# A two-branch transformer layer with FP4-rounded weights and activations: rounding in five passes, transposes moved to DMA, and the MLP stages fused

**Profiler page.** How to read it: one execution, slowest core, us unless ns; L and a number is a source line. 1 busy time by engine, 2 the same in 40 slices (tenths; PEclk the granted TensorE clock), 3 DMA queues, 4 the chain that set the end, 5 groups by cost and what they waited for, 6 DMA issues and landing times.

```text
span 7139.5 us, 58299 instructions; the slowest of 8 cores (7062.0 to 7139.5 us)
## 1 busy us (share of the span) xinstructions
PE 2700.8 (38%) x10905; PEld 1144.1 (16%) x11098; DVE 3880.3 (54%) x8760; ACT 2051.6 (29%) x4067; POOL 3.2 (0%) x13
## 2 busy tenths in 40 slices
PE   0066446643214033375003555522222322222299
PEld 0022122211101011132001222211111111111043
DVE  0500330033676866524886777667777777777522
ACT  0133223321222222221223333323333333333211
POOL 0000000000000000000000000000000000000000
PEclk9988678866556566677556667755555555555598
DMA  8500010013111110000113222221101110111254
GB/s 100 144 22 24 31 46 23 19 40 77 36 40 34 37 35 32 31 24 26 49 37 93 88 88 88 84 64 41 41 28 41 41 40 29 41 41 41 71 177 172
DMA packets 227699, 396.08 MB, mean 55 GB/s; under 512 B 147861, under 2 KB 147989, under 8 KB 217626
## 3 DMA queue, kind: packets, MB, share of 16 engines
q1 hardware_dynamic: 226778, 375.57, 16.2%
q0 software_dynamic: 576, 16.78, 2.1%
HBM read 246.44 MB, written 145.33 MB: 55 GB/s over the span
## 4 chain that ended last, share of the span: by engine, by line
PE 31%; issue 25%; DVE 20%; ACT 12%; DMA 6%; SPq 5%; DVEq 1%; ACTq 0%
PE ups L1121 5%; PE gps L1067 5%; PE kvg_ps L394 4%; PE d_ps L1219 4%; PE c1ps L911 3%; SPq L195 2%; PE c2ps L939 2%; DMA xqu<-xqT_h 2%; PE q_ps L443 2%; PE prA L588 2%; DVE gld L1133 1%; DMA winw<-L_ffn_w_up 1%; PE xp4t L1153 1%; DMA winw<-L_ffn_w_gate 1%; DMA xa<-x 1%
## 5 line engine op out<-in xcount | busy, mean ns | idle before, releaser
L1153 PE MATMUL xp4t<-ident_b,hq 128*128 128x128 bf16 x704 | 179.1, 262 | 1308.4 <-ACT hqf L1159 1259.9
L1121 PE MATMUL ups<-wquT,xqu 128*128 128x512 bf16 (+1 forms) x1504 | 381.8, 424 | 240.8 <-DMA xqu<-xqT_h 207.6
L363 DVE SCALAR_TENSOR_TENSOR xn<-xn,rstd_all,rep_s 128x1024 bf16<-128x1024 f32 x32 | 41.1, 1285 | 689.7 <-ACT xn L352 689.7
L1133 DVE TENSOR_TENSOR gld<-gld,up 128x2816 f32<-128x2816 f32 x32 | 98.9, 3092 | 562.0 <-ACT up L1130 562.0
L891 PE MATMUL xp2t<-ident_b,xn 128*128 128x128 bf16 x256 | 64.5, 265 | 875.2 <-DVE xn L879 664.0
L1067 PE MATMUL gps<-wqgT,xqf 128*128 128x512 bf16 (+1 forms) x1504 | 372.1, 416 | 31.6 <-ACT xqf L1056 31.6
L1049 PE MATMUL xp3t<-ident_b,xq 128*128 128x128 bf16 x256 | 67.8, 265 | 825.2 <-DVE xq L729 796.0
L1219 PE MATMUL d_ps<-wqdT,hln 128*128 128x512 bf16 x1379 | 334.2, 405 | 59.8 <-DMA hln<-hqT_h 51.9
L690 ACT ACTIVATE qb_sgn<-qb_u 128x704 f32<-128x704 f32 x128 | 101.1, 790 | 838.9 <-DVE qb_u L683 838.1
L394 PE MATMUL kvg_ps<-qkvT,fmsup 128*128 128x512 bf16 x992 | 302.6, 470 | 29.7 <-ACT fmsup L378 25.0
L911 PE MATMUL c1ps<-fm,conv1T 128*128 128x512 bf16 x1000 | 264.5, 431 | 104.5 <-ACT hddf L920 96.6
(11 more groups left out here) (243 smaller groups left out, 6743.2 us busy)
## 6 DMA issues: line engine op xcount, KB each, us to landing
xa<-x SPq DMA_DIRECT2D x160, 512.0 KB, 3.7
gate_h<-gate SPq DMA_DIRECT2D x32, 1408.0 KB, 5.7
gld<-gate_h SPq DMA_DIRECT2D x32, 1408.0 KB, 7.0
hqT_h<-hqf SPq DMA_DIRECT2D x32, 704.0 KB, 3.8
hln<-hqT_h SPq DMA_DIRECT2D x32, 704.0 KB, 5.4
out<-otl SPq DMA_DIRECT2D x32, 512.0 KB, 3.0
winw<-L_ffn_w_gate SPq DMA_DIRECT2D x22, 512.0 KB, 3.6
winw<-L_ffn_w_up SPq DMA_DIRECT2D x22, 512.0 KB, 3.9
```

The source lines that it names most:

```text
L1121: S.add("pe", lambda pe, b=b, ic=ic, cgo=cgo, cgw=cgw, cgi=cgi: pe.matmul(u_ps[cgi % 4][:, 0:cgw], xqu[b][:, P * ic:P * (ic + 1)], wquT[:, ...
L1133: S.add("v", lambda v, b=b: v.tensor_tensor(gld[b][:], gld[b][:], up_t[b][:], op.mult), waits=["a2_g%d" % t, "a2_ue%d_5" % t], inc="V", ev ...
L1153: S.add("pe", lambda pe, b=b, ic=ic: pe.transpose(xp4_ps[ic % 2], hq[b][:, P * ic:P * (ic + 1)], ident_b[:]), waits=tw, inc="PE", ev="a2_t ...
```

**Timings so far.**

- time, median of 3 runs: 7168.35 us (7108.07 to 7231.71)
- profiled execution, span of the slowest core: 7139.5 us
- spans of all cores: 7062.0 to 7139.5 us
- PE (TensorE matmul) busy: 2700.8 us (38%), 10905 instructions
- DVE (VectorE) busy: 3880.3 us (54%), 8760 instructions
- ACT (ScalarE) busy: 2051.6 us (29%), 4067 instructions
- POOL (GpSimd) busy: 3.2 us
- DMA: 396.08 MB, mean 55 GB/s

**Reference program.**

```python
def fp4_quant_dequant(x):                 # blocks of 16 along the last dim
    xb = x.reshape(shape[:-1] + (shape[-1] // 16, 16))
    scale = maximum(max(abs(xb), axis=-1, keepdims=True) / 6.0, 1e-12)
    xn = xb / scale
    idx = searchsorted([0.25, 0.75, 1.25, 1.75, 2.5, 3.5, 5.0], abs(xn))
    return ([0, 0.5, 1, 1.5, 2, 3, 4, 6][idx] * sign(xn) * scale).reshape(shape)
def fp4_linear(x, w):
    return einsum('bsk,nk->bsn', fp4_quant_dequant(x), fp4_quant_dequant(w))
def attn_and_mlp(x):                      # 16 heads of 64
    q, k, v = split(rmsnorm(x, scale1) @ qkv_w.T)          # qkv_w 3072 x 1024
    q, k = exp(-0.5 * q * q), exp(-0.5 * k * k)
    kv = einsum('bhnd,bhne->bhde', k, v)
    z = 1.0 / (einsum('bhnd,bhd->bhn', q, k.sum(2)) + 1e-6)
    x = x + gamma * (einsum('bhnd,bhde,bhn->bhne', q, kv, z) @ proj_w.T + proj_b)
    h = gelu(rmsnorm(x, scale2) @ conv1_w.T + conv1_b)     # conv1_w 2048 x 1024
    return x + gamma * (h @ conv2_w.T + conv2_b)
xn = layernorm(x)                         # x: 16 x 2048 x 1024 float32
s = attn_and_mlp(xn)
h = silu(fp4_linear(xn, w_gate)) * fp4_linear(xn, w_up)    # both weights 2816 x 1024
g = silu(fp4_linear(h, w_down))                            # 1024 x 2816
out = x + s * g
```

**Modification.** The program is rewritten. The rounding has five full-width VectorE passes (block maximum, scaling, and three passes that add and subtract a large constant), a native reciprocal, and one absolute value on ScalarE, which is queued after the first VectorE step of the next task. The second half of one task is laid between the steps of the next. Activations are transposed by DMA, and the attention branch's weights arrive transposed from the host, with the scales folded into them as they are cast. The rounding of weights and of 23 of the 32 input tiles is pumped, by a time credit, between the matmul groups of the attention and MLP stages; the q groups are spread over the tiles that follow. Attention, projection and MLP run in one loop over eight groups of four tiles. Gate, up, the product's rounding and down run in one last loop with all three weights in SBUF, the down product one tile behind. Small per-row operations, bias additions and some weight casts are on GpSimd.

```diff
-            S.add("v", lambda v: v.tensor_tensor(u2, u, u, op.mult),
-                  waits=[e("u")], inc="V", ev=e("u2"))
-            yield
-            S.add("sc", lambda sc: sc.activation(sgn, u, AF.Sign),
-                  waits=[e("u")], inc="SC", ev=e("sgn"))
-            yield
-            S.add("sc", lambda sc: sc.activation(s5, u2, AF.Sign, bias=thrB[:, 0:1]),
-                  waits=[e("u2"), "thrB"], inc="SC", ev=e("s5"))
-            yield
-            S.add("sc", lambda sc: sc.activation(s6, u2, AF.Sign, bias=thrB[:, 1:2]),
-                  inc="SC", ev=e("s6"))
-            yield
-            S.add("sc", lambda sc: sc.activation(s7, u2, AF.Sign, bias=thrB[:, 2:3]),
-                  waits=[e("sgn")], inc="SC", ev=e("s7"))
-            yield
-            S.add("v", lambda v: v.tensor_scalar(tA, u2, 0.0625, None, op.is_gt),
-                  waits=[e("u2")], inc="V", ev=e("tA1"))
-            yield
-            S.add("v", lambda v: v.scalar_tensor_tensor(tB, u2, 0.5625, tA, op.is_gt, op.add),
-                  waits=[e("tA1")], inc="V", ev=e("tB1"))
-            yield
-            S.add("v", lambda v: v.scalar_tensor_tensor(tA, u2, 1.5625, tB, op.is_gt, op.add),
-                  waits=[e("tB1")], inc="V", ev=e("tA2"))
-            yield
-            S.add("v", lambda v: v.scalar_tensor_tensor(tB, u2, 3.0625, tA, op.is_gt, op.add),
-                  waits=[e("tA2")], inc="V", ev=e("tB2"))
-            yield
-            S.add("v", lambda v: v.tensor_tensor(s5, s5, s6, op.add),
-                  waits=[e("s5"), e("s6")], inc="V", ev=e("sadd"))
-            yield
-            S.add("v", lambda v: v.scalar_tensor_tensor(s6, s5, 0.5, s7, op.mult, op.add),
-                  waits=[e("s7"), e("sadd")], inc="V", ev=e("smul"))
-            yield
-            S.add("v", lambda v: v.scalar_tensor_tensor(tA, tB, 0.5, s6, op.mult, op.add),
-                  waits=[e("smul")], inc="V", ev=e("tA3"))
-            yield
-            sb_ = sca.rearrange("p nb -> p nb ()").broadcast_to([P, nb, 16])
-            S.add("v", lambda v: v.tensor_tensor(
-                tB.rearrange("p (nb b) -> p nb b", b=16),
-                sgn.rearrange("p (nb b) -> p nb b", b=16), sb_, op.mult),
-                waits=[e("sgn"), e("tA3")], inc="V", ev=e("tBs"))
-            yield
-            S.add("v", lambda v: v.scalar_tensor_tensor(dst_ap, tA, 2.0, tB, op.add, op.mult),
-                  waits=[e("tBs")], inc="V", ev=done_ev)
...
+        def stage1(k, W, first, src_ev):
+            nb = W // 16
+            y = xf[k % 3][:, 0:W]
+            am, sc_, rc = (z[k % 2][:, 0:nb] for z in (q_am, q_sc, q_rc))
+            if first is not None:
+                first()
+                yield 1250
+            S.add("v", lambda v: v.tensor_reduce(am, blk(y), AX, op.max,
+                                                 apply_absolute_value=True),
+                  waits=[src_ev, opt("q_nq%d" % (k - 3))], ev="q_am%d" % k)
+            yield W * 1.06 + 160
+            S.add("v", lambda v: v.tensor_scalar(sc_, am, 1.0 / 6.0, 1e-12, op.mult, op.max),
+                  waits=["q_am%d" % k, opt("q_out%d" % (k - 2))], ev="q_sc%d" % k)
+            yield 200
+            S.add("v", lambda v: v.reciprocal(rc, sc_), waits=["q_sc%d" % k], ev="q_rc%d" % k)
+            yield 700
+            S.add("v", lambda v: v.scalar_tensor_tensor(blk(y), blk(y), TIE, bc(rc, nb),
+                                                        op.mult, op.mult),
+                  waits=["q_rc%d" % k], ev="q_y%d" % k)
+            yield W * 1.06 + 160
+        def coarse(k, W):
+            S.add("sc", lambda s: s.activation(gam[k % 2][:, 0:W], xf[k % 3][:, 0:W], AF.Abs,
+                                               scale=BIG),
+                  waits=["q_y%d" % k, opt("q_out%d" % (k - 2))], ev="q_g%d" % k)
+        def stage2(k, W, dst, dst_free, post):
+            nb = W // 16
+            y = xf[k % 3][:, 0:W]
+            sc_ = q_sc[k % 2][:, 0:nb]
+            gm_ = gam[k % 2][:, 0:W]
+            S.add("v", lambda v: v.scalar_tensor_tensor(y, gm_, FLOOR, y, op.max, op.add),
+                  waits=["q_g%d" % k, "q_y%d" % k], ev="q_t%d" % k)
+            yield W * 1.06 + 160
+            S.add("v", lambda v: v.scalar_tensor_tensor(gm_, gm_, FLOOR, y, op.max, op.subtract),
+                  waits=["q_t%d" % k], ev="q_nq%d" % k)
+            yield W * 1.06 + 160
+            S.add("v", lambda v: v.scalar_tensor_tensor(blk(dst), blk(gm_), -1.0, bc(sc_, nb),
+                                                        op.mult, op.mult),
+                  waits=["q_nq%d" % k] + list(dst_free), ev="q_out%d" % k)
+            post(k)
+            yield W * 1.06 + 160
+        def period(a, b, mid):
+            a = list_steps(a)
+            b = list_steps(b)
+            for n, who in enumerate("aabababa" if a.n == 5 else "aababab"):
+                src = a if who == "a" else b
+                if n == 1:
+                    mid()
+                c = src.step()
+                if c:
+                    yield c
+            for src in (a, b):
+                while True:
+                    c = src.step()
+                    if c is None:
+                        break
+                    yield c
...
+        def both(cur, prev):
+            a = b = None
+            if cur is not None:
+                k = cur["k"]
+                a = (5 if "first" in cur else 4,
+                     stage1(k, cur["W"], cur.get("first"), cur["ev"]))
+            if prev is not None:
+                k = prev["k"]
+                if "post" in prev:
+                    dst, post = prev["dst"], prev["post"]
+                    free = [opt(e) for e in prev["free"]]
+                else:
+                    dst, free = ob[k % 2][:, 0:prev["W"]], [opt("q_st%d" % (k - 2))]
+                    post = stored(prev)
+                b = (3, stage2(k, prev["W"], dst, free, post))
+            def mid():
+                if prev is not None:
+                    coarse(prev["k"], prev["W"])
+            for c in period(a, b, mid):
+                yield c
...
+        def pump(ns):
+            if pump_it[0] is None:
+                pump_it[0] = stream()
+            credit[0] += ns
+            while credit[0] > 0:
+                c = next(pump_it[0], None)
+                if c is None:
+                    credit[0] = 0.0
+                    return False
+                credit[0] -= c
+            return True
...
+        def turn(t):
+            c = t % 8
+            S.add("sc", lambda s: s.activation(xn1_of(t)[:], x_of(t)[:], AF.Identity,
+                                               scale=vr[t % 4][:, 0:1], bias=m1_r[:, c:c + 1]),
+                  waits=["mrs%d" % t, "x%d" % t, opt("xn1T%d" % (t - 2))], ev="xn1_%d" % t)
+            S.add("sy", lambda s: s.dma_start_transpose(out=xn1T[:, c, :, :], in_=xn1_of(t)[:]),
+                  waits=["xn1_%d" % t, opt("kv%d_3" % (t - 8)), opt("q%d_7" % (t // 4 - 2))],
+                  inc="XT%d" % (t % 4), ev="xn1T%d" % t)
...
+        def kv_group(t, gi):
+            b = t % 2
+            n = ngroup[0]
+            ngroup[0] += 1
+            bk = bank(3 + n % 3)
             for ic in range(8):
...
+        QS = {0: {1: 3, 2: 4, 3: 5}, 1: {1: 6, 3: 7}}
+        zero_acc(0)
+        for t in range(4):
+            kv_group(t, 0)
+            kv_group(t, 1)
+        nw = 0
+        for t in range(NT):
+            for gi in range(4):
+                if t < 4 and gi < 2:
+                    continue
+                kv_group(t, gi)
+                if t >= 4:
+                    pump(PA[0])
+                if t >= 4 and gi in QS.get(t % 4, {}):
+                    q_group(t // 4 - 1, QS[t % 4][gi])
+                    pump(PA[2])
+                if t < 2:
+                    continue
+                if gi == 2 and t + 2 < NT:
+                    turn(t + 2)
+                    if t + 4 < NT:
+                        load_x(t + 4)
+                if gi == 3 and t + 3 < NT:
+                    stats(t + 3)
...
+            if t % 4 == 3 and t < NT - 1:
+                for qc in range(3):
+                    q_group(t // 4, qc)
+                    pump(PA[2])
...
+        for s in range(NS):
+            nxt = s + 1 < NS
+            if s + 1 == NS:
+                for e in wd_ev:
+                    need_task(e)
+                load_xqT(0)
+                load_xqT(1)
+            for oc in range(16):
+                conv1(s, oc)
+                if nxt and oc in (2, 4, 6, 8):
+                    prep_xc(4 * (s + 1) + (oc - 2) // 2)
+                pump(PC[0])
+                if nxt and oc in (1, 3, 5, 7):
+                    attn(4 * (s + 1) + oc // 2)
+                    attn_z(4 * (s + 1) + oc // 2)
+                    if oc == 7 and s + 2 < NS:
+                        load_phq(s + 2)
+                    if oc == 7 and s + 2 == NS:
+                        up_block(2, ["at31"])
```

(158 more changed lines are left out.)

1680 lines of the change are left out of this document (622 added, 1058 removed).

**Effect.** New time over old: 0.3215, so faster.

The kernel takes 2,302.98 us (median of 5 runs, 2,294.84 to 2,393.77) against 7,168.35 us: 0.3215 of the time before, 95% interval 0.3191 to 0.3238. The profiled execution has a span of 2,293.3 us.

A forecast was written before the change was run, and what follows sets the result against it. VectorE's rounding chain was taken to bound the kernel before, TensorE the one after: 2,040 us of TensorE + 90 start + 60 change of weights and tail + about 230 mutual waits = 2,420 us, range 2,220 to 2,800 us.

The forecast's parts named there:

- VectorE's chain of rounding bounds the kernel before: Up stage before the change: VectorE busy 1,495 of 2,000 us, TensorE only 526, and weights rounded with nothing else to do.
- VectorE will have 1,730 us: Whole kernel after: rounding 1,300 us plus some 430 us of other VectorE work, against 3,880 us.
- The fit of 1.04 ns an element and 0.155 us fixed: VectorE rounding passes: cost from 0.889 us over 704 elements and 0.689 us over 512; five passes make 990 + 150 us.
- The estimate for scale and reciprocal: VectorE in each of 196 rounding tasks: an estimated 0.8 us a task without a profile row, 155 us in all.
- ScalarE, put at 1,000 us: Whole kernel after: about 1,000 us of ScalarE work, by 0.882 us per 704 elements, and no bound.
- TensorE will have 2,040 us and becomes the bound: Whole kernel after: 8,320 matmuls make 2,000 us, small ones 40 us; TensorE binds if VectorE's work lies beside it in every stage.
- 0.240 us a matmul: Time per 512-column matmul, from 1,187 matmuls in 284.5 us in the old down stage at clock 0.92.
- 1,472 transposes: Number of TensorE transposes in the kernel before that the change was to remove.
- the start (90): Beginning of the new kernel: 90 us before the first weights are cast, added to TensorE's time.
- the change of weights and the tail (60): New kernel's change of weights and its tail: 60 us added to TensorE's time.
- waits (230): New kernel: about 230 us in which VectorE and TensorE wait for each other.
- the DMA transposes take 4.1 us for 8 blocks and 6.5 us for 22: Activation transposes in the new kernel: these costs each, taken from the profile, with issue a tile ahead.

**Why the prediction was right.**

**What made the kernel faster, first.** Two causes, shown by running each without the other. With the five-pass rounding alone in the old stages the kernel took 5,662 us; with the new layout alone, VectorE loaded with about as much rounding time as before, 4,449 us; with both, 2,303 us against 7,168. The layout is the larger part (3,359 us once the rounding is cheap), and the rounding is worth more in the new layout (2,146 us, of which some 200 may be due to a load that was made a little too heavy) than in the old (1,500 us). "The layout" is everything but the rounding: the order, the fused stages, the transposes by DMA, no statistics stage, fewer bytes through DRAM, small operations on GpSimd. Only three parts of it were run apart. DMA transposes alone in the old stages, issued from ScalarE's queue, took the time from 5,662 to 5,584 us. Putting the down product of a tile right behind its own rounding in the new kernel, which also ends the laying of a tile's last rounding beside the next tile's, cost 431 us, and taking the weights' and inputs' rounding out from between the matmul groups cost 396 us. So order is the largest cause found within the layout; the other 2,450 us or so of its 3,359 were not taken apart.

**Predicted: VectorE's chain of rounding bounds the kernel before.** Right as to the up stage and the weights, incomplete as to the rest. When VectorE's work in the up stage fell from 1,536 to 675 us with the new rounding alone, the stage fell from 2,080 to 1,410 us; the MLP stage with the rounding of the weights fell from 2,029 to 1,317 us. The attention stages, with the statistics, took 1,775 us before and 1,783 us with the new rounding: no rounding is in them. They take 490 us in the new kernel, without the projection and the product of the queries. In the old ones TensorE was busy 766 of 1,419 us:

```profile
356.00:1775.00 1419.00, 765.94 (x3275) 317.60 (x3331) 272.83 (x478) 429.85 (x928) 0.00 (x0) 0.76 0.12 36
```

It waited 246 us for VectorE's normalized tile and 242 us for the attention's result, 32 times each, once a tile. So both were waits on one tile's chain, which the prediction had not counted.

**Predicted: VectorE will have 1,730 us.** Measured 1,655. The fit of 1.04 ns an element and 0.155 us fixed gave 1.22 us for a pass over 1,024 elements, and the scaling pass took 1.216. The estimate for scale and reciprocal was 0.8 us; the reciprocal of 64 values takes 0.544 us and the scale 0.19 us where nothing disturbs it. ScalarE, put at 1,000 us, has 787 and is no bound.

**Predicted: TensorE will have 2,040 us and becomes the bound, if VectorE's work lies beside it in every stage.** It had 1,941. The term was 0.240 us a matmul, from the old down stage at clock 0.92; in the last loop the clock is 1.00 over 200 us, the whole stretch is matmuls, and each takes 0.216 us (44 in 9.50 us). I also counted 1,472 transposes where there were 1,728, which enters nothing in the sum. TensorE is the bound in the last loop, where it is busy 939 of 995 us. In attention (383 of 460 us) and MLP (615 of 805 us) the work doesn't lie beside it as smoothly as the credits were to arrange. With all but one pass of the rounding left out the kernel took 1,964 us, 340 less: by the profiles 245 us of that is TensorE's idle time and 88 us its busy time, at the lower clock.

The clock goes with how busy TensorE is. In the old up stage, busy a quarter of the time, the granted clock was 0.57, near the lower of its two levels, 1.2 GHz; where the weights were rounded in one piece it was 0.50 over the 550 us in which TensorE stood still; in the last loop, where it never stops, it is 1.00, 2.4 GHz. The Trainium skill, "TensorE: Matmul & The Clock Gate", section "What's actually happening", gives these two levels and makes them depend on how busy the engine was before. The traces agree, with 0.50 and 1.00. The same page, section "Step-by-step: what each phase is for", gives 216 ns from one 512-column matmul to the next at full clock; by the last loop, 0.216 us, that agrees too.

**Predicted: some 380 us for the start (90), the change of weights and the tail (60) and waits (230).** Measured 2,293 - 1,941 = 352 us. TensorE's idle time was 26 us before its first matmul with weights at 30.5 us, 77 us in attention, 190 in MLP and 59 in the last loop with the change of weights and the tail. So the waits of the two first stages, 267 us, were more than the 230, and the start was a third of what it was put at: the two errors partly cancel, and that is luck. With the rounding left out 107 us remain, so some 245 of the 352 hang on the rounding.

**Predicted: the DMA transposes take 4.1 us for 8 blocks and 6.5 us for 22, and are issued a tile ahead.** Measured 3.0 to 3.2 us from issue to landing for most of them. In the new kernel TensorE waits 47 us in all for the transposed product, and 354 us when the down product isn't a tile behind.

**So the number, 2,420 us, was 5% high.** Of the 127 us above the profiled span, 99 are TensorE's busy time and 28 the rest. A matmul took 0.216 us at full clock and not 0.240, which alone would make 200 us; the lower clock in attention and MLP (0.93 and 0.89) took about half of that back. That the clock of the old down stage, 0.92, came so near the new kernel's mean, 0.93, is luck: no row before showed what it would be.

**What stays open.** Most of the layout's gain, as said above: how much of the 1,290 us between the attention stages comes from order, how much from dropping the statistics pass, and how much only from the projection's having moved to the next stage, was not run apart, nor was the fusing of the stages without their loads and stores. The late place of the absolute value and the spreading of the q groups were not taken back by themselves. VectorE's idle time that ends with the absolute value, 332 us in all, says that this step is often the last on its chain; only 9 us of it lie in the 200 us of the last loop in which TensorE never stops.

**What to carry to other kernels.**

Cutting the work of the busiest engine pays in full only where no other engine's turn then opens a gap (here 1,500 us came of 1,908): look at each stage for waits that occur once per tile and last as long as another engine's part of it, and put one tile of lag or another stage's work in there. Look also at what stands ahead in the queue of the engine that is waited for: in the old up stage the copies or DMA transposes of a rounded tile stood behind the next tile's rounding in ScalarE's queue. A transpose moved off TensorE gained next to nothing while that chain stayed serial. In the new kernel the DMA transposes are hidden by the lag; what TensorE transposes would have cost there was not run. When two engines are both above 70% in the profile, run once with one of them relieved: here that gave 340 us, which the busy shares don't tell.

**What the hardware showed that was not expected.**

VectorE's passes with two inputs in SBUF stretch while GpSimd works on a tile. The duration of one pass (min/median/max ns) in the kernel after:

```profile
L241 DVE SCALAR_TENSOR_TENSOR xf<-gam,xf x196: 947/1222/3426, 77.1 to 2273.0; 128x1024 f32<-128x1024 bf16 x156, 128x768 f32<-128x768 bf16 x40
...
L215 DVE TENSOR_REDUCE q_am<-xf x196: 940/1212/1222, 72.2 to 2269.0; 128x64 f32<-128x1024 f32 x156, 128x48 f32<-128x768 f32 x40
...
L219 DVE TENSOR_SCALAR q_sc<-q_am x196: 141/190/2216, 73.5 to 2270.0; 128x64 f32<-128x64 f32 x156, 128x48 f32<-128x48 f32 x40
```

and with the rounding in one piece, where it doesn't run beside GpSimd's passes:

```profile
L241 DVE SCALAR_TENSOR_TENSOR xf<-gam,xf x196: 947/1222/1227, 378.0 to 2678.8; 128x1024 f32<-128x1024 bf16 x156, 128x768 f32<-128x768 bf16 x40
```

The pass with two tiles as inputs (L241) goes up to 3.4 us and the block maximum with a single one (L215) never over 1.22. Within the kernel after itself, 163 of the 196 passes of L241 have no GpSimd instruction beside them and take at most 1.23 us; the 22 that overlap one of its passes over 128x1024 take 2.4 us on average. Passes that read one of their two inputs from PSUM don't stretch: 47 of the 96 that scale the attention's result overlap such a GpSimd pass, and none takes over 0.56 us. The number of inputs isn't all of it: the small scale operation (L219) reads one tile and still goes from 0.19 to as much as 2.2 us. One pass of L241 in the timeline, with what GpSimd did:

```profile
803.94 2.47 DVE L241 SCALAR_TENSOR_TENSOR xf<-gam,xf 128x768 f32<-128x768 bf16 x1 [0.58 <-ACT gam L231]
```

```profile
803.25 2.35 POOL L673 TENSOR_TENSOR xa<-xa,gb 128x1024 f32<-128x1024 f32 x1 [1.20 <-ACT xa L669]
```

A pass of 768 columns, 0.95 us otherwise, takes 2.47 and ends 0.8 us after GpSimd's pass. In all VectorE is busy 1,655 us with its 2,013 instructions beside GpSimd and 1,585 us with the same instructions when the rounding stands apart. The Trainium skill, "GPSIMD Engine Reference", section "8. Key points", says that GpSimd shares its SBUF interfaces with VectorE, with contention for instructions in a 2-port perf mode or with two SBUF inputs. The traces agree as to the two inputs; whether the scale operation ran in such a mode no trace shows. 70 us of VectorE's busy time is what it came to here.
